# Softmax normalisation of an attention stage: before the output transpose, or after it

### What is the reference?

```python
# b = 8 (one per core), s = 2048, e = 1024, h = 16 heads of hd = 64
q = jnp.einsum('bse,hde->bshd', x, Wq) + bq
k = jnp.einsum('bse,hde->bshd', x, Wk) + bk
v = jnp.einsum('bse,hde->bshd', x, Wv) + bv
mask = jnp.triu(jnp.full((s, s), -jnp.inf, dtype=x.dtype), k=1)
scores = (jnp.einsum('bqhd,bkhd->bhqk', q, k) + mask) * inv_scale
attn = jax.nn.softmax(scores, axis=-1)
out = jnp.einsum('bhqk,bkhd->bqhd', attn, v)
return out.reshape(b, s, h * hd)
```

### What does the change do?

The reciprocals, their broadcast matmuls and the two multiplies at the end of a head pair go. ScalarE instead writes 65 partitions (the output and, in row 64, its sum) straight into `sTqe` and `sTqo`. The transposes carry 65 columns a head, four heads to a bank in four banks. After them each row of 128 queries has its 16 sums beside the heads; VectorE copies, takes one reciprocal of 128x16 and multiplies the row in place, packing 65 columns a head to 64, before the store. The first scores of a head pair no longer wait for the evacuation; the first accumulation does.

```diff
-    sTqe = nc.alloc_sbuf_tensor_at("sTqe", [64, NP * 512], F32, offset=_wa)
-    sTqo = nc.alloc_sbuf_tensor_at("sTqo", [64, NP * 512], F32, offset=_wa + 16384)
+    sTqe = nc.alloc_sbuf_tensor_at("sTqe", [65, NP * 512], F32, offset=_wa)
+    sTqo = nc.alloc_sbuf_tensor_at("sTqo", [65, NP * 512], F32, offset=_wa + 16384)
...
+    s0c = [nc.alloc_sbuf_tensor_at(f"s0c{i}", [128, H * 65], F32,
+                                   offset=_wa + 36864 + i * 4160) for i in range(2)]
+    rsum = nc.alloc_sbuf_tensor("rsum", [128, 16], F32)
...
                     if kc == 0:
                         p.te.wait_ge(p.ved.h, ve_vall)
                         p.te.wait_ge(p.sed.h, se_qkv[-1])
-                        if se_o_prev is not None:
-                            p.te.wait_ge(p.sed.h, se_o_prev)
-                        if ve_fin_prev is not None:
-                            p.te.wait_ge(p.ved.h, ve_fin_prev)
+                        if se_exp_prev is not None:
+                            p.te.wait_ge(p.sed.h, se_exp_prev)
+                        if hp == 0 and ve_str_last is not None:
+                            p.te.wait_ge(p.ved.h, ve_str_last)
                     if kc >= 2:
                         p.te.wait_ge(p.sed.h, se_exp[kc - 2])
                     p.te.matmul(sa_[:],
...
                         p.te.wait_ge(p.ved.h, ve_mask)
                     else:
                         p.te.wait_ge(p.sed.h, se_exp[kc])
+                    if kc == 0 and se_stq_prev is not None:
+                        p.te.wait_ge(p.sed.h, se_stq_prev)
                     headA, headB = 2 * hp, 2 * hp + 1
                     vA = vsb[:, kc * H * 65 + headA * 65: kc * H * 65 + headA * 65 + 65]
                     vB = vsb[:, kc * H * 65 + headB * 65: kc * H * 65 + headB * 65 + 65]
...
                     te_av[kc] = p.ted.bump()
 
                 te_fin = te_av[nkc - 1]
-                p.ve.wait_ge(p.ted.h, te_fin)
-                p.ve.reciprocal(rrow[:], pq[4][64:65, :]).then_inc(p.ved.h, 1)
-                ve_rA = p.ved.bump()
+                se_exp_prev = se_exp[nkc - 1]
                 p.se.wait_ge(p.ted.h, te_fin)
-                p.se.activation(osbA[:], pq[4][0:64, :], AF.Identity)
-                p.se.activation(osbB[:], pq[5][0:64, :], AF.Identity).then_inc(p.sed.h, 1)
-                se_o = p.sed.bump()
-                p.te.wait_ge(p.ved.h, ve_rA)
-                p.te.matmul(pq[6][0:64, :], onesf[:], rrow[:], start=True,
-                            stop=True).then_inc(p.ted.h, 1)
-                te_bcA = p.ted.bump()
-                p.ve.wait_ge(p.ted.h, te_bcA)
-                p.ve.reciprocal(rrow[:], pq[5][64:65, :]).then_inc(p.ved.h, 1)
-                ve_rB = p.ved.bump()
-                p.te.wait_ge(p.ved.h, ve_rB)
-                p.te.matmul(pq[7][0:64, :], onesf[:], rrow[:], start=True,
-                            stop=True).then_inc(p.ted.h, 1)
-                te_bcB = p.ted.bump()
-
-                p.ve.wait_ge(p.ted.h, te_bcB)
-                p.ve.wait_ge(p.sed.h, se_o)
                 if hp == 0 and qt >= 1:
-                    p.ve.wait_ge(p.ted.h, te_str)
+                    p.se.wait_ge(p.ted.h, te_str)
                 cs = hp * 512
-                p.ve.tensor_tensor(sTqe[:, cs:cs + 512], osbA[:], pq[6][0:64, :],
-                                   ALU.mult)
-                p.ve.tensor_tensor(sTqo[:, cs:cs + 512], osbB[:], pq[7][0:64, :],
-                                   ALU.mult).then_inc(p.ved.h, 1)
-                ve_sT = p.ved.bump()
-                se_o_prev = se_o
-                ve_fin_prev = ve_sT
+                p.se.activation(sTqe[:, cs:cs + 512], pq[4][0:65, :], AF.Identity)
+                p.se.activation(sTqo[:, cs:cs + 512], pq[5][0:65, :], AF.Identity) \
+                    .then_inc(p.sed.h, 1)
+                se_stq_prev = p.sed.bump()
+            se_stq_all = se_stq_prev
 
             for tt in range(4):
                 ssl = tt % 2
-                p.te.wait_ge(p.ved.h, ve_sT)
+                p.te.wait_ge(p.sed.h, se_stq_all)
                 if ve_str_last is not None:
                     p.te.wait_ge(p.ved.h, ve_str_last)
                 for hp in range(NP):
+                    b = hp // 4
+                    c = (hp % 4) * 65
                     p.te.transpose(
-                        pq[0][:, hp * 64:(hp + 1) * 64],
+                        pq[b][:, c:c + 65],
                         sTqe[:, hp * 512 + tt * 128: hp * 512 + (tt + 1) * 128],
-                        identf[0:64, 0:64])
+                        identf[0:65, 0:65])
                     inst = p.te.transpose(
-                        pq[1][:, hp * 64:(hp + 1) * 64],
+                        pq[2 + b][:, c:c + 65],
                         sTqo[:, hp * 512 + tt * 128: hp * 512 + (tt + 1) * 128],
-                        identf[0:64, 0:64])
+                        identf[0:65, 0:65])
                 inst.then_inc(p.ted.h, 1)
                 te_str = p.ted.bump()
                 p.ve.wait_ge(p.ted.h, te_str)
...
                     std_ = [p.std0, p.std1][ssl]
                     p.ve.wait_ge(std_.h, std_base[ssl] + 16 * ((qt * 4 + tt) // 2))
                 p.ve.tensor_copy(
-                    strided_ap(s0st[ssl], 0, [[128, 8], [1, 64]]),
-                    pq[0][:].rearrange("pp (h c) -> pp h c", h=8))
+                    strided_ap(s0c[ssl], 0, [[130, 4], [1, 65]]),
+                    strided_ap(pq[0], 0, [[65, 4], [1, 65]]))
                 p.ve.tensor_copy(
-                    strided_ap(s0st[ssl], 64, [[128, 8], [1, 64]]),
-                    pq[1][:].rearrange("pp (h c) -> pp h c", h=8)) \
+                    strided_ap(s0c[ssl], 4 * 130, [[130, 4], [1, 65]]),
+                    strided_ap(pq[1], 0, [[65, 4], [1, 65]]))
+                p.ve.tensor_copy(
+                    strided_ap(s0c[ssl], 65, [[130, 4], [1, 65]]),
+                    strided_ap(pq[2], 0, [[65, 4], [1, 65]]))
+                p.ve.tensor_copy(
+                    strided_ap(s0c[ssl], 4 * 130 + 65, [[130, 4], [1, 65]]),
+                    strided_ap(pq[3], 0, [[65, 4], [1, 65]])) \
                     .then_inc(p.ved.h, 1)
+                ve_str_last = p.ved.bump()
+                p.ve.drain()
+                p.ve.reciprocal(rsum[:], strided_ap(s0c[ssl], 64, [[65, 16], [1, 1]]))
+                p.ve.drain()
+                p.ve.tensor_tensor(
+                    strided_ap(s0c[ssl], 0, [[64, 16], [1, 64]]),
+                    strided_ap(s0c[ssl], 0, [[65, 16], [1, 64]]),
+                    AP(rsum[:].tensor, rsum[:].offset,
+                       [list(rsum[:].ap[0]), [1, 16], [0, 64]]),
+                    ALU.mult).then_inc(p.ved.h, 1)
                 ve_str_last = p.ved.bump()
                 std_ = [p.std0, p.std1][ssl]
                 p.sy.wait_ge(p.ved.h, ve_str_last)
                 p.sy.dma_start(
                     out=s0_h.ap()[(qt * 4 + tt) * 128:(qt * 4 + tt + 1) * 128, :],
-                    in_=s0st[ssl][:]).then_inc(std_.h, 16)
+                    in_=s0c[ssl][:, 0:D]).then_inc(std_.h, 16)
                 std_.bump(16)
-            ve_fin_prev = ve_str_last
```

More of the change, by code:

```diff
@@ L319, in narrative @@
         std_base = [p.std0.v, p.std1.v]
-        se_o_prev = None
-        ve_fin_prev = None
+        se_exp_prev = None
+        se_stq_prev = None
         ve_str_last = None
```

### Where does the old version spend its time?

One profiled execution on the slowest core, in us unless ns is written; L12 is line 12 of the kernel. 1 busy time (PEld: TensorE's weight loads), 2 busy tenths in 40 slices (PEclk: granted clock), 3 DMA queues, 4 the chain that ended last, 5 costly groups with the idle time before them and its releaser, 6 DMA issues.

```text
span 7752.4 us, 47150 instructions; the slowest of 8 cores (7636.2 to 7752.4 us)
## 1 busy us (share of the span) xinstructions
PE 3883.5 (50%) x15688; PEld 1564.3 (20%) x15688; DVE 2727.9 (35%) x4313; ACT 1126.1 (15%) x1840; POOL 54.0 (1%) x67
## 2 busy tenths in 40 slices
PE   3734444442022323232230444662689988898892
PEld 1300101000011111111120211221334433343341
DVE  2232222114765564656557522122312111211112
ACT  2212222221000000000000022111211111111111
POOL 0000000000000000000000000000000000000000
PEclk9855555555556656575655767776799999997796
DMA  3000000000000000000001252116021022202203
GB/s 79 1 11 0 11 0 11 0 0 30 30 22 9 13 19 3 22 0 22 13 0 37 82 133 53 17 33 174 17 44 32 12 44 44 36 8 44 44 1 127
DMA packets 104764, 248.20 MB, mean 32 GB/s; under 512 B 39984, under 2 KB 40496, under 8 KB 103504
## 3 DMA queue, kind: packets, MB, share of 16 engines
q0 software_dynamic: 62720, 84.73, 7.0%
q1 hardware_dynamic: 41808, 160.45, 6.0%
HBM read 287.80 MB, written 41.94 MB: 43 GB/s over the span
## 4 chain that ended last, share of the span: by engine, by line
PE 49%; DVE 25%; ACT 8%; DMA 6%; issue 5%; DVEq 5%; another core or an unknown queue 0%; POOL 0%; ACTq 0%; SPq 0%; POOLq 0%
PE pq L1324 12%; PE pq L1350 12%; PE pq L666 4%; PE pq L993 4%; PE pq L379 3%; ACT a_expA L356 2%; PE pq L671 2%; DMA d_b2r<-b_row 2%; PE pq L341 2%; DVE b_q L478 2%; DVE b_q L494 2%; DVE b_q L488 2%; ACT a_expB L357 2%; PE pq L381 2%; PE pq L269 1%
## 5 line engine op out<-in xcount | busy, mean ns | idle before, releaser
L1324 PE MATMUL pq<-d_tT,d_w1e 128*128 128x512 bf16 x4096 | 944.8, 395 | 36.0 <-ACT d_hTh L1332 36.0
L1350 PE MATMUL pq<-d_w2e,d_hTh 128*128 128x512 bf16 x4096 | 923.7, 389 | 33.0 <-ACT d_hTh L1332 33.0
L1366 DVE SCALAR_TENSOR_TENSOR d_acc<-pq,d_comb,d_acc 128x512 f32<-128x512 f32 x256 | 192.2, 751 | 1690.6 <-PE pq L1350 1690.6
L1332 ACT ACTIVATE d_hTh<-pq,d_b1s 128x512 bf16<-128x512 f32 x512 | 351.5, 687 | 1297.6 <-PE pq L1324 1297.6
L1324 PEld LDWEIGHTS pq<-d_tT,d_w1e 128*128 128x128 bf16 x4096 | 413.0, 101 | 566.5 <-issue 191.1
L1350 PEld LDWEIGHTS pq<-d_w2e,d_hTh 128*128 128x128 bf16 x4096 | 406.4, 100 | 550.2 <-issue 159.6
L379 PE MATMUL pq<-a_expA,a_vsb 128*65 128x512 bf16 x320 | 194.2, 607 | 552.7 <-DVE a_expB L368 289.0
L701 PE MATMUL pq<-b_ident_s,b_hb 128*128 128x128 bf16 x352 | 52.7, 299 | 806.2 <-DVE b_hb L496 806.2
L365 DVE TENSOR_TENSOR a_expA<-a_expA,a_masks_s 128x512 bf16<-128x512 bf16 x128 | 54.5, 426 | 928.0 <-ACT a_expB L357 928.0
L993 PE MATMUL pq<-c_xn2T,c_wsl 128*128 128x512 bf16 x1024 | 288.8, 434 | 160.1 <-ACT c_ga L1003 79.3
L356 ACT ACTIVATE a_expA<-pq 128x512 bf16<-128x512 f32 x320 | 191.1, 597 | 1043.8 <-PE pq L345 1043.8
(11 more groups left out here) (201 smaller groups left out, 4217.4 us busy)
## 6 DMA issues: line engine op xcount, KB each, us to landing
d_w1e<-w1T POOLq DMA_DIRECT2D x8, 4096.0 KB, 26.7
d_w2e<-w2T POOLq DMA_DIRECT2D x8, 4096.0 KB, 27.1
b_wrow<-wgu SPq DMA_DIRECT2D x44, 512.0 KB, 3.9
b_xt<-x SPq DMA_DIRECT2D x32, 512.0 KB, 4.6
b_wdr<-wd SPq DMA_DIRECT2D x8, 1408.0 KB, 6.9
a_xt<-x SPq DMA_DIRECT2D x16, 512.0 KB, 3.6
s<-a_s0st SPq DMA_DIRECT2D x16, 512.0 KB, 2.7
b_st_<-s SPq DMA_DIRECT2D x16, 512.0 KB, 5.4
```

The source lines that it names most:

```text
L1324: inst = p.te.matmul(bank[:], w1e[:, j * MOE_H + hc * 128: j * MOE_H + (hc + 1) * 128], tT[:, j * S + hf * 512: j * S + (hf + 1) * 512], s ...
L1332: p.se.activation(hTh[:, hc * 512:(hc + 1) * 512], bank[:], AF.Gelu, bias=b1s[:, e * 16 + hc: e * 16 + hc + 1]) \
L1350: inst = p.te.matmul(bank[:], hTh[:, j * 512 + tr * 128: j * 512 + (tr + 1) * 128], w2e[:, j * D + dh * 512: j * D + (dh + 1) * 512], star ...
```

### How long did it take before?

| what | value |
|---|---|
| median of three runs | 7821.54 us (7662.66 to 7883.13) |
| the profiled execution | 7753.91 us |
| its span, slowest core | 7752.4 us |
| PE busy | 3883.5 us (50%) |
| DVE busy | 2727.9 us (35%) |
| ACT busy | 1126.1 us (15%) |

### What was expected?

Attention, where engines take turns, was taken as bound by the serial tail at each head pair's end. 388 us saved less 32 us added gives 356 us, hence 7398 or 7466 us by base; predicted 7430 us, range 7290 to 7530.

### Faster or slower?

The kernel now needs 4.6% less time.

The kernel after takes 7480.05 us in the median (7301.94 to 7717.11, 10 runs), the kernel before, run beside it, 7841.27 us (7662.66 to 8039.32, 10 runs). The two ranges are wide because in some runs the cores of a die are granted a lower TensorE clock; the ratio, taken from the undisturbed runs alone, is 0.9536, 95% interval 0.9453 to 0.9619: 4.6% less time. The ratio of the two medians is the same, 0.9539.

The account below looks back on a forecast made before the run.

Parts of the forecast that it names:

- 28 tails lose about 12.2 us each: End of a head pair in attention: of 13.29 us from first evacuation to next exponential, about 1.1 us stays.
- Four tails ahead of the transposes lose about 11.5 us: Head-pair ends followed by transposes: about 11.5 us less each; with the 28 other tails, 388 us together.
- 16 store steps cost 2 us more each, 32 us in all: Store steps, on the path: shorter copies, 16-column reciprocal, 1.2 us wide multiply and drains add 2 us to 3.54 us each.
- The sum, 356 us: Whole kernel: 388 us off the tails less 32 us added in store steps, 4.6% of the profiled 7752 us.
- The granted clock stays at 0.50: Attention stage: TensorE stays at the 1.2 GHz level; if closer spacing raised it, time would fall towards 7250 us.
- The other side: Store steps, strongest way to within 2% (chance 0.04): 14 us more a step returns 224 us, time near 7690 us.

### Why was the prediction right?

The main cause: at the end of each of 32 head pairs the kernel before made TensorE and ScalarE wait through a serial chain of 13.29 us (12.69 us where the transposes followed), reciprocal, broadcast matmul, reciprocal, broadcast matmul, two multiplies, next scores, which the change takes off the path; 0.97 us of evacuations stay (1.33 us ahead of the transposes). The distance between evacuations of neighbouring pairs fell from 27.94 to 15.72 us in the first query tile and by the same 12.2 us in every other. Attention ended 359.06 us earlier, at 1484.58 instead of 1843.64 us, and the measured ratio of 0.9536 (interval 0.9453 to 0.9619) is that: 359 of the profiled 7753.9 us are 4.6%.

- **28 tails lose about 12.2 us each.** Right: 12.22 us (27.94 - 15.72, and 39.79 - 27.56 = 12.23 in the next tile), 342 us in all. The rest of the tail was forecast as 1.1 us and is 0.97 us, since the next exponential follows the second evacuation 0.47 us after its start; in exchange the first accumulation of a pair comes about 0.1 us later after its exponentials.
- **Four tails ahead of the transposes lose about 11.5 us.** Right: from first evacuation to first transpose it was 874.52 - 861.83 = 12.69 us before and 687.70 - 686.37 = 1.33 us after, 11.4 us less, 45 us in four.
- **16 store steps cost 2 us more each, 32 us in all.** Right, slightly too dear: a step went from 3.54 to 5.37 us, 1.83 us more, 29.3 us in all. The reciprocal of 128x16 took 0.25 us, the multiply 1.23 us, as another 128x1024 product in float (1224 ns) of the kernel before had said.
- **The sum, 356 us.** Measured 359; by its parts 342 + 45 - 29 = 358 us, and the first tail itself came 1.2 us earlier than before (332.94 against 334.18 us on core 0), behind projections that the change doesn't touch.
- **The granted clock stays at 0.50.** Right: from 1075 to 1460 us, in the last query tile, TensorE was busy 187.83 of 385 us after, 49%, and the granted clock was 0.50, the 1.2 GHz level. It was 0.50 in the 1400 to 1600 us of before too, with 46 to 47% busy. The cadence of an unmasked key block is 2.96 us in both. It is the round from exponentials through accumulation to the next scores, in which ScalarE waits 1.88 us for the scores and TensorE 1.39 us for the exponentials, and the change doesn't touch it.
- **The other side, a strided VectorE pass that costs 14 us more a step.** Not met: the copies from 65-column strips took 0.43 us for 260 columns and the in-place packing multiply cost no more than an unpacked one.
- **The time, 7430 us in a range of 7290 to 7530 us.** The median was 7480 us, inside the range. The size of the change was right; the level was in part luck. The forecast stood between two sums, 7398 us from the profiled run of before and 7466 us from the median of its three runs. The median went by the second: 7841 us in ten runs of before, less 356, gives 7485 us. The profiled run of after took 7309 us, 89 us less than the first, because the profiled run of before had lost time behind attention (below). Of the ten runs of after five lie in the range and five above it, with none between 7394 and 7566 us, so that the median is the middle of a gap.

That it is the chain, and which part of it, the runs with single edits show. With copies in place of the reciprocals in the kernel before, the tail was 7.95 us and attention ended 171.9 us earlier: what two reciprocals of one row cost beyond two copies is under half of the gain. The rest is in what remained of the chain, copies, broadcast matmuls, multiplies, handovers and the late start of the next scores; of these only the last was taken apart by a run. With the reciprocals' 213.8 us of work put back into the kernel after, and nobody waiting for them, at most 58.5 us came back, all but 0.9 us of it where a mask or a copy on the same engine stood behind them: it is the place on the path and not the work that was expensive. With the next scores made to wait for the evacuation again, 27.3 us came back: letting TensorE run ahead is a small part.

The trace also says why 512 sums in a row are a bad shape. A reciprocal took 164 ns for one column, 254 ns for 16 and 3352 ns for 512, which is 6.2 ns a column ((3352 - 164) / 511). The 512 columns lay on 1 partition; on 128 partitions 32 and 64 columns took 344 and 545 ns in the kernel before, 6.0 ns a column over the 164 ns, so the number of partitions hardly counts. A copy out of PSUM goes from 0.43 us for 260 columns to 0.69 us for 512, about 1.0 ns a column. After the transpose the same 8,192 sums of a query tile take 4 reciprocals of 16 columns, 1.0 us, in place of 16 of 512 columns, 53.6 us. The Trainium skill, VectorE: DVE Perf Modes, First, the fixed hardware budget, says that the reciprocal is done by iterative division with a repeat count of 8; the trace agrees in kind, with about six times a copy's time for each column, and doesn't show the reason.

The spans of the slowest cores of the two profiled runs, core 5 before and core 1 after, differ by more than the 359 us of attention, 7752.4 - 7307.2 = 445 us. The surplus lies behind attention and is for the most part the clock's: on core 5 the part after attention took 7752.4 - 1842.51 = 5909.9 us before and 7279.6 - 1484.07 = 5795.5 us after, with TensorE busy 3038.94 and 2942.73 us in it for the same 13,126 matmuls, at a mean granted clock of 0.73 and 0.75. On core 0, with 0.75 in both, it took 5817.8 and 5808.5 us.

### What carries over to other kernels?

Follow a short-shape operation (1x512) to who waits for it: if everyone does, its latency times the trip count is what it costs, with the handovers around it, and the busy share won't tell. The scale of each query of a transposed output can be carried through the transpose as one more row, and applied behind it, where it is a scalar of a partition. Work that stays belongs where nobody waits for it: the same reciprocals cost 5.80 us a pair in front of a mask and nothing where the mask was 12 us away.

### What did the runs show of the hardware?

The projections before attention are the same instructions in all these programs, with TensorE busy all the time, and yet the granted clock there differed from core to core. In the profiled run of the kernel before, windows of 160 to 300 us of cores 5 and 6 read:

```profile
160.00:300.00 140.00, 140.00 (x649) 63.22 (x648) 16.55 (x24) 40.56 (x59) 0.00 (x0) 1.00 0.00 1
160.00:300.00 140.00, 140.00 (x534) 57.69 (x533) 6.14 (x9) 40.55 (x59) 0.00 (x0) 0.81 0.00 1
```

Cores 6 and 7 were granted 0.81, the six others 1.00; with the scores' wait put back it was cores 0, 1, 4 and 5 (0.81 to 0.82), with the unwaited reciprocals cores 6 and 7 (0.86 and 0.87); in the kernel after and with the copies, none. It came in pairs of neighbouring cores, and with the scores' wait put back core 0 reached its first evacuation 36.0 us later than in the kernel after. The Trainium skill, TensorE: Matmul & The Clock Gate, Seeing it yourself, tells of a peak-current limiter that grants 13/16 (81.2%) once three cores of a die run dense matmuls. The size agrees with the 0.81; the trigger doesn't as it is put there, for a whole die, since all four cores of a die were dense in this stretch and only two, or none, of them were held. For a reader of such traces it means that a difference of some tens of us is compared from a mark behind the disturbed stretch, or not at all.
